# The add of two logarithms in the attention stage, moved from VectorE to GpSimd

## The edit

`dve_lsum`, the add, is taken out of VectorE's list, where it stood ahead of each group's product and scans. `pool_lsum` does the same add on GpSimd. It waits for the same two logarithms, and also for the product of the next group (pvs), behind which VectorE's scans of that group begin. The cast loads that GpSimd issued behind the scans of group n + 8 now stand behind the add of that group; the first six, issued as soon as a staging buffer was loaded, now stand behind the add of group 6.

```
@@ VectorE @@
-    def dve_lsum(e, n):
-        e.wait_ge(lnb, n + 1)
-        e.wait_ge(l1s, n + 1)
-        e.tensor_tensor(qs[n % 2][:], qs[n % 2][:], Bs[n % 2], ALU.add).then_inc(lsum, 1)
...
         for n in range(NC * NT):
             c, d = n // NT, n % NT
-            if n:
-                dve_lsum(e, n - 1)
             dve_scan(e, n)
...
-        dve_lsum(e, NC * NT - 1)
         dve_resid(e, NC * NT - 9)
@@ GpSimd @@
+    def pool_lsum(e, n):
+        e.wait_ge(lnb, n + 1)
+        e.wait_ge(l1s, n + 1)
+        if n + 1 < NC * NT:
+            e.wait_ge(pvs, n + 2)
+        e.tensor_tensor(qs[n % 2][:], qs[n % 2][:], Bs[n % 2], ALU.add).then_inc(lsum, 1)
+
     def pool_attention(e):
-        e.wait_ge(wst_ld[2], 16 * 4)
-        for i in range(6):
-            pool_wcast(e, 0, i)
-        for n in range(NC * NT - 8):
-            e.wait_ge(scb, n + 9)
-            for i in range(6 + 2 * n, 6 + 2 * n + 2):
-                if i < 40:
-                    pool_wcast(e, i // 8, i % 8)
-            if n == 18:
+        for n in range(NC * NT):
+            pool_lsum(e, n)
+            if n == 6:
+                e.wait_ge(wst_ld[2], 16 * 4)
+                for i in range(6):
+                    pool_wcast(e, 0, i)
+            if n > 7:
+                for i in range(2 * n - 10, 2 * n - 8):
+                    if i < 40:
+                        pool_wcast(e, i // 8, i % 8)
+            if n == 26:
                 e.wait_ge(zs, NG + 4)
                 e.memset(bass.AP(yn, 0, [[NT * XP, 128], [XP, NT], [1, 1]]), 0.0).then_inc(ynz, 1)
```

## The program it belongs to

```
def _wkv(k, v, time_decay, time_first):
    ew = jnp.exp(-jnp.exp(time_decay))
    e0 = jnp.exp(time_first + k[:, 0])
    a0, b0 = e0 * v[:, 0], e0
    def step(carry, kv):
        a, b = carry
        kt, vt = kv
        ek = jnp.exp(kt)
        a = ew * a + ek * vt
        b = ew * b + ek
        return ((a, b), a / (b + WKV_EPS))
    ...
xn = _ln(x, ln1_g, ln1_b)
xp = _shift(xn)
k = (xn * mix_k + xp * (1.0 - mix_k)) @ Wk
v = (xn * mix_v + xp * (1.0 - mix_v)) @ Wv
r = jax.nn.sigmoid((xn * mix_r + xp * (1.0 - mix_r)) @ Wr)
wkv = _wkv(k, v, time_decay, time_first)
x = x + r * wkv @ Wo
```

## The kernel as it stood

| | us |
|---|---|
| median of 3 runs | 1206.19 |
| lowest, highest | 1194.37, 1256.79 |
| the profiled execution, its own time | 1196.67 |
| its span, slowest core (5) | 1194.9 |
| spans of the 8 cores | 1171.8 to 1194.9 |

### One profiled run, no edit

The page is one execution under the profiler, slowest core; times in us unless marked ns, Lnnn a source line. Parts: engine busy times, 40 slices in busy tenths (PEclk is TensorE's granted clock), DMA queues, the critical chain, the costliest instruction groups (busy, mean ns, idle before and its releaser), DMA issues.

```text
span 1194.9 us, 17853 instructions; the slowest of 8 cores (1171.8 to 1194.9 us)
## 1 busy us (share of the span) xinstructions
PE 1034.9 (87%) x5112; PEld 491.2 (41%) x5112; DVE 623.3 (52%) x1486; ACT 507.0 (42%) x911; POOL 249.9 (21%) x306
## 2 busy tenths in 40 slices
PE   1767888989969699997999999999999877997994
PEld 0322333434424244443455434454444543553541
DVE  5879898987723114454145641355311653434763
ACT  6696646546413252343531445313340411224663
POOL 0001111110021142211222102222000243544441
PEclk9997898989989899998999999999999878998986
DMA  9847768886299978656999489998779647855850
GB/s 283 283 144 158 139 86 165 174 151 172 91 315 316 292 234 204 96 121 193 245 165 128 137 230 224 156 123 169 221 197 313 221 144 269 292 189 192 276 202 36
DMA packets 116268, 231.35 MB, mean 194 GB/s; under 512 B 10742, under 2 KB 54518, under 8 KB 116176
## 3 DMA queue, kind: packets, MB, share of 16 engines
q1 hardware_dynamic: 71440, 147.48, 40.1%
q0 software_dynamic: 44736, 82.75, 35.3%
HBM read 224.60 MB, written 77.73 MB: 253 GB/s over the span
## 4 chain that ended last, share of the span: by engine, by line
PE 58%; DMA 11%; DVE 11%; DVEq 8%; issue 5%; ACT 4%; ACTq 2%; SPq 1%; POOL 0%; POOLq 0%
PE bank L627 37%; PE bank L872 12%; DMA x_hbm<-xr 3%; DVEq L1181 3%; DMA wr<-wfr_b 2%; PE bank L712 2%; DMA xin<-x_hbm 2%; PE bank L844 2%; DVEq L1157 2%; DVEq L1191 1%; DVE xm_r L1169 1%; DMA cg<-comb_hbm,tok_u 1%; DMA wst<-Wk 1%; PE bank L826 1%; PE bank L699 1%
## 5 line engine op out<-in xcount | busy, mean ns | idle before, releaser
L627 PE MATMUL bank<-ym,wr 128*128 128x512 bf16 x1024 | 233.7, 386 | 19.5 <-ACT kk L1073 16.2
L627 PE MATMUL bank<-Wfv_s,kk 128*128 128x512 bf16 x896 | 197.3, 379 | 0.0
L872 PE MATMUL bank<-Wxp,xgT 128*128 x704 | 176.7, 409 | 9.1 <-ACT xgT L1121 8.1
L627 PEld LDWEIGHTS bank<-ym,wr 128*128 128x128 bf16 x1024 | 100.2, 100 | 144.3 <-issue 35.8
L1369 DVE TENSOR_TENSOR bank<-bank,rr 128x512 f32<-128x512 f32 x32 | 22.4, 700 | 208.2 <-PE bank L627 187.1
L627 PEld LDWEIGHTS bank<-Wfv_s,kk 128*128 128x128 bf16 x896 | 87.2, 98 | 101.2
L1073 ACT ACTIVATE kk<-bank 128x512 bf16<-128x512 f32 x128 | 75.8, 595 | 122.7 <-PE bank L627 121.3
L1343 DVE TENSOR_TENSOR kk<-kk 128x512 bf16<-128x512 bf16 x128 | 54.9, 436 | 132.6 <-ACT kk L1073 132.4
L872 PEld LDWEIGHTS bank<-Wxp,xgT 128*128 128x128 bf16 x704 | 71.6, 104 | 96.3 <-issue 45.7
L1479 DVE SCALAR_TENSOR_TENSOR cg<-bank,rwc,cg 128x512 f32<-128x512 f32 x88 | 62.0, 746 | 82.9 <-PE bank L872 73.5
L627 PE MATMUL bank<-xm_k,Wk_sb 128*128 128x512 bf16 x256 | 67.5, 414 | 22.1 <-DVE xm_k L1169 21.9
(11 more groups left out here) (193 smaller groups left out, 1466.5 us busy)
## 6 DMA issues: line engine op xcount, KB each, us to landing
wr<-wfk_b SPq DMA_DIRECT2D x16, 2048.0 KB, 15.8
vst<-Wfv SPq DMA_DIRECT2D x16, 1024.0 KB, 10.8
wexp_b<-WexpT POOLq DMA_DIRECT2D x64, 256.0 KB, 22.9
Wxp<-wexp_b SPq DMA_DIRECT2D x8, 2048.0 KB, 14.3
xin<-x SPq DMA_DIRECT2D x16, 512.0 KB, 5.4
wfk_b<-Wfk POOLq DMA_DIRECT2D x32, 256.0 KB, 9.0
xr<-x SPq DMA_DIRECT2D x16, 512.0 KB, 7.0
x_hbm<-xr SPq DMA_DIRECT2D x16, 512.0 KB, 9.2
```

What stands on the lines that cost most here:

```text
L627: m = e.matmul(out, lhs(kt), rhs(kt), start=(kt == 0), stop=(kt == n - 1))
L872: m = e.matmul(YB[YBI[t]][h][:], xgT[t % XTR][:, kt * 128:(kt + 1) * 128], Wxp[kt][:, bass.ds(start + h * C, C)], start=(i == 0), stop=(i ...
```

## Timing with the edit

The edit cost 1.2% of the run time.

The changed kernel takes 1212.05 us (median), the kernel before 1203.98 us with the run made beside it. The ratio is 1.0116, with a 95% interval of 1.0064 to 1.0167: some 14 us slower, where 9 us less were forecast. The medians are over all executions and the ratio is over those alone in which no die was slow, which is why the ratio says more than the 8 us between the medians.

A forecast was written before the change was run, and what follows sets the result against it. VectorE and TensorE were taken to limit the attention in turn; 0.6 us off VectorE in 18 groups gave 11 us, 9 kept. From 1206 us, leaning to the lower earlier runs, that gave 1195 us, range 1180 to 1212.

The forecast's parts named there:

- VectorE bounds much of the attention: Attention: VectorE needs 7.56 us a group with one mix, 10 us with two, against TensorE's 6.9 us.
- the add lies on the path in about 18 of 32 groups: Attention's chain of waits: the add is on the path where VectorE leads, in about 18 of the 32 groups.
- TensorE leads behind a chunk's last mix: Attention, groups behind a chunk's last mix: TensorE is the limit there and the add has slack.
- The sum of the forecast: VectorE's list in the attention: 0.6 us less in each of 18 groups, 11 us, of which 9 are kept.
- The length of GpSimd's add: GpSimd, each group: adding 512 elements per partition with two inputs was estimated to take 1.0 to 1.4 us.
- its result comes in time: From product's end to the multiplication: 2.6 us, leaving GpSimd about 1.75 us, so the sum is just in time.
- The latency: Attention groups: the add starts only with the product's end; 2.6 us remain until the multiplication needing its result.
- The way to a slower kernel: SBUF reads, every group: add takes 3 us, multiplication waits 1.3; some 29 us more, 1235 us; over 2% slower 0.05.
- most of the gain would be kept: Behind the attention, 325 to 420 us, DMA queues 97% busy: 9 us of the 11 us gain kept.

## Review

### Why the prediction was wrong

The main cause of the slowdown (a ratio of 1.0116, some 14 us, where 9 us less were forecast): VectorE's scan is held until GpSimd's add has ended. The first of a group's two scans took 1.28 us before and 2.26 us after in 22 of the 24 groups of the last three chunks, while the move took only 0.6 us off VectorE's list. Where VectorE leads, a group grew by 0.37 us from one product exp(k) * v to the next (7.56 to 7.93, 10.05 to 10.42). The groups without a mix, in which VectorE's list and TensorE's products both needed about 6.9 us, grew to 7.27 us. Twenty such groups make 7.7 us of the 15.0 us that the attention grew. With the cast loads back at their old times and GpSimd's memset behind the next add, 7.9 us remained. By the whole time these two repairs showed no gain that can be told (ratios of 1.0136 with the loads back and 1.0122 with both), so the split of the loss rests on the attention alone.

Point by point:

- That VectorE bounds much of the attention, and that the add lies on the path in about 18 of 32 groups, came out near: 20 groups answered to the change, by 0.30 to 0.51 us each. That TensorE leads behind a chunk's last mix was not right throughout. In groups 14 and 15 VectorE ran its 6.9 us without a wait, and when the add left its list and nothing was held, they fell to 6.66 and 6.29 us.
- The sum of the forecast took 0.6 us a group off VectorE, 18 times, and put nothing against it. This was the step that failed. The sum counted the removed add and took the rest of VectorE's list as unchanged. The row to count again was the scan beside the add. 0.60 us saved and 0.98 us held make 0.37 us lost, not 0.6 gained; over 20 groups that is about 19 us between the forecast and what came.
- The length of GpSimd's add, estimated as 1.0 to 1.4 us, was right (1.26), and so was the conclusion that its result comes in time: in the group looked at the exp ended at 230.72 us, and the multiplication that needs it began at 232.17 us without a wait. The latency was not the danger in these groups. With the add on VectorE between the two scans, so that the sum came later still, the groups of 7.56 and 10.05 us stayed as they were; near the attention's end and in one group of the first chunk it cost 0.6 to 2.1 us.
- The way to a slower kernel was named, GpSimd and VectorE disturbing each other, but mis-formed: it had the add stretched to 3 us and the multiplication waiting for it, 29 us in all. In truth the add kept its 1.26 us, with one exception of 1.76 us, and VectorE paid. A reader who looks for the disturbance in GpSimd's rows hardly finds it.
- What the hold costs by itself: with the cast loads at their new place, the add kept on VectorE and a second add on GpSimd, of constant tables into a buffer that nobody reads, in 16 groups, the scan took 2.33 us, a group in which VectorE leads 1.04 us more, and the attention 12.5 us more than without it. The ratio to the kernel before went from 1.0061 to 1.0144. Against the same kernel without a second add, the real add's move to GpSimd made the attention 9.3 us longer (278.2 to 287.5 us).
- The new place of the cast loads was not in the sum at all. The first six moved from 99 to 116 us; the DMA engines then stood still from 100 to 110 us and were full from 120 us on, and the residual came 2.0 us late. Moved alone, without GpSimd's add, the loads made the kernel 0.6% slower (1.0036 to 1.0087) and the attention 5.7 us longer; with the add on GpSimd, their way back gave 2.1 us of the attention. The first price is larger by 3.6 us in groups 27 and 28, near the attention's end, where VectorE waited longer for a load of x. That wait reached 6.1 us and was seen on all 8 cores. In the changed kernel, whose loads stand at the same place, it was at most 2.8 us and on four cores; why, stays open.
- Nor was the order in GpSimd's list: a memset that waits for a layer norm stood ahead of the add of group 27, which then began at 303.95 us, and VectorE waited 1.88 us for the exp behind it. With the loads at their old place and the memset moved behind that add, the time from the product of group 28 to the next fell from 14.28 to 10.83 us.
- That most of the gain would be kept through the stretch behind the attention, where the DMA queues are full, was not tried, as there was no gain. The stretch is as before (0.96 of the DMA engines against 0.97), and of 17.4 us in the median span 15.0 arose in the attention.

The trace of the kernel before had a warning. GpSimd's casts of 128x1024 are not its only wide work there: its page has 16 of 128x2048 too. One of these starts at 323.24 us, and a pair of VectorE's multiplications with both inputs in SBUF runs beside it (timeline before, core 5):

```profile
323.24 1.89 POOL L1570 CAST Wfv_s<-vst 128x2048 bf16<-128x2048 f32 x1 [31.45 <-DMA vst<-Wfv]
323.73 2.15 DVE L1343 TENSOR_TENSOR kk<-kk 128x512 bf16<-128x512 bf16 x2 [0.82 <-ACT kk L1073]
```

Two of 0.42 us take 2.15 us. The source view of this line has a maximum of 1680 ns against a median of 425.

The Trainium skill, "SBUF — State Buffer", section "Who interferes with whom", states the rule: a VectorE instruction with two SBUF inputs contends with a GpSimd instruction that reads SBUF, whichever issues first keeps the shared ports for its whole length, and the other fully blocks; one with at most one SBUF input, outside the modes that use both ports, does not contend. This case's traces agree on each point: the scan (2.26 for 1.28 us), a multiplication of one element per partition (1.26 for 0.16) and a mix (1.79 for 0.75) were held behind an add that started first, and the add took 1.76 us where a scan had started first; the statistics beside the add (0.68 us) were not held. By that rule the 0.08 us by which the add started ahead of the scan decided who paid, and the forecast would have set about 1 us lost a group against the 0.6 gained.

### What to carry to other kernels

Work moved from VectorE to GpSimd is not taken off VectorE when the instruction that then runs beside it reads two operands from SBUF. Count the hold against VectorE's list (here 0.98 us behind an add of 1.26), and move the work only if the hold is less than what was taken off, or let it fall beside instructions with one SBUF input (in two groups where it did, the interval fell from 6.9 to 6.7 and 6.3 us). Look in the trace of before for a maximum far above the median in a VectorE line whose neighbour on GpSimd is wide. And when an engine gets work that others wait for, read its whole list again: what already stood there (a memset with a late semaphore, loads that were paced by something else) now delays them or is delayed itself.

### What the runs showed of the hardware

- The hold is a full wait, not a share: a multiplication of 1 element per partition took 1.26 us beside an add of 1.27 us, and a scan of 1.28 us took 2.26. It works both ways: the add that began at 303.95 us, while VectorE's second scan ran (303.40 to 304.66), took 1.76 us and not 1.26.
- It doesn't depend on the tiles: an add of constants into a scratch buffer held the scan (2.33 us) as the add on the kernel's own data did (2.26). In both traces the scan ended 1.08 us behind the end of the add; the 0.07 us come from its start, 0.02 and not 0.08 us behind the add's.
- Statistics with one input in SBUF were not held: 0.68 us beside an add that had started 0.06 us ahead of them.
- GpSimd adds 128x512 f32 in 1.26 us, VectorE in 0.69 us.
